# Row maxima carried to the second pass by 4-byte transfers, with the first pass eight key tiles ahead

### What is the reference?

```python
x = L0_attn_x                       # (4, 2048, 256), float32; 16 heads of 16
Q, K, V = x @ Wq + bq, x @ Wk + bk, x @ Wv + bv
scores = einsum('bqhd,bkhd->bhqk', Q, K) * 16 ** -0.5
scores = scores + slopes[:, None, None] * (key - query)      # ALiBi
out = einsum('bhqk,bkhd->bqhd', softmax(scores), V).reshape(4, 2048, 256) @ Wo + bo
x = layernorm(x + out)
x = layernorm(x + (gelu(x @ U1 @ V1 + b1) @ U2 @ V2 + b2))   # U1: 256x64, V1: 64x1024
```

### What was edited?

The turn on TensorE, its copy on ScalarE and the slot that they took in the score banks are gone. The split maxima (128 partitions of 32 numbers) are stored to a tensor in device memory, and after a wait for that store four transfers read them back element by element into the two rows. `SKEW` goes from 4 to 8. Of pass 1, 48 chunks instead of 40 run among the projections, half of them in batch 2 instead of all in batch 3, and the order of the transfers in that stage is changed to suit. ScalarE waits for free room in `probs` once for two key tiles instead of once for each.

```diff
-SKEW = 4
+SKEW = 8
+PAIRS_IN_VALUES = {2: (0, 2, 4, 6), 3: (0, 2, 4, 6)}
...
     def slot_of(head, b):
-        return 1 + head * (BLOCKS + 1) + b + (1 if b >= TURN_AT and head < BH - 1 else 0)
+        return head * BLOCKS + b
...
+    def early_pair(b, tile, group):
+        places = [(2, i, None) for i in range(1, QK, 2)] + [(2, None, i) for i in PAIRS_IN_VALUES[2]]
+        places += [(3, i, None) for i in range(1, QK, 2)] + [(3, None, i) for i in PAIRS_IN_VALUES[3]]
+        if (b, tile, group) not in places:
+            return []
+        n = 2 * places.index((b, tile, group))
+        return [divmod(n, CH), divmod(n + 1, CH)]
...
                 def load_max(head):
-                    sp.wait_ge(slot_read, read(turn_slot(head)))
+                    sp.wait_ge(max_split, head + 1)
+                    sp.dma_start(maxima[head], neg_parts[head % 2][:, :]).then_inc(max_stored, 16)
+                    sp.wait_ge(max_stored, 16 * (head + 1))
                     for j in range(NB):
                         a = j % 2 * 64
                         sp.dma_start(q2[head % 2][a + RM:a + R2, j // 2 * N:(j // 2 + 1) * N].rearrange("i (t q) -> i t q", q=P),
-                                     neg_rows[head % 2][j * 2 * RT:(j + 1) * 2 * RT, :]).then_inc(max_in[head % 2], 16)
+                                     maxima[head, :, j * 2 * RT:(j + 1) * 2 * RT].rearrange("q (i t) -> i t q", i=2),
+                                     allow_slow_non_contiguous=True).then_inc(max_in[head % 2], 16)
...
                 first_phase["load_next_x"](sp, 1)
                 first_phase["store_rows"](sp, 0)
-                first_phase["store_values"](sp, 0)
-                first_phase["load_next_x"](sp, 2)
-                first_phase["store_rows"](sp, 1)
                 load_rows(0)
                 load_rows(1)
                 sp.wait_ge(ones_set, 8)
                 store_parts(0)
+                first_phase["store_values"](sp, 0)
+                load_pass1(0)
+                first_phase["load_next_x"](sp, 2)
                 load_rows(2)
-                load_pass1(0)
+                store_parts(1)
+                load_pass1(1)
+                first_phase["store_rows"](sp, 1)
                 sp.wait_ge(ramps_in, 32)
                 load_pass2(0)
-                store_parts(1)
+                store_parts(2)
                 load_rows(3)
-                load_pass1(1)
-                store_parts(2)
                 first_phase["store_values"](sp, 1)
                 first_phase["load_next_x"](sp, 3)
-                for b in range(2, B):
-                    first_phase["store_rows"](sp, b)
-                    first_phase["store_values"](sp, b)
+                load_pass2(1)
+                first_phase["store_rows"](sp, 2)
+                first_phase["store_values"](sp, 2)
                 load_max(0)
-                during(0)
+                load_pass1(2)
+                first_phase["store_rows"](sp, 3)
+                first_phase["store_values"](sp, 3)
+                load_rows(4)
+                store_parts(3)
+                load_max(1)
...
-                def turn_max(head):
-                    pe.wait_ge(max_split, head + 1)
-                    if head == 0:
-                        pe.wait_ge(chunk_read, CH + FIRST + 1)
-                    else:
-                        wait_slot(turn_slot(head))
-                    nc.tensor.matmul(turned_max(head), neg_parts[head % 2][:, :], ident[:, :],
-                                     start=True, stop=True).then_inc(max_turned, 1)
...
-                        if t * NB + 2 * half == TURN_AT and head < BH - 1:
-                            turn_max(head + 1)
...
-                def copy_max(head):
-                    act.wait_ge(max_turned, head + 1)
-                    nc.scalar.copy(neg_rows[head % 2][:, :], turned_max(head)).then_inc(slot_read, 1)
+                def probs_free(tile):
+                    act.wait_ge(half_added, (tile + 1) * 2)
...
                     for t in range(NT):
-                        act.wait_ge(half_added, (head * NT + t + 1) * 2)
                         for half in range(2):
...
                             exp_block(head, t, 2 * half)
+                            if half == 1 and t % 2 == 1:
+                                probs_free(head * NT + t + 2)
                             exp_block(head, t, 2 * half + 1)
...
```

More of the change, by code:

```diff
@@ L266, with attention @@
 VH = N // 2
-TURN_AT = 13 * NB + 2
 FIRST = 2 * SKEW
-def attention(nc, ctx, pairs, rows, coarse, fine, ramps, alibi, v_rows, out_raw, identity_in):
+def attention(nc, ctx, pairs, rows, coarse, fine, ramps, alibi, v_rows, maxima, out_raw):
     def sb(name, shape, dt=F32):
@@ L292, in attention @@
     neg_parts = two(sb, "neg_parts", [P, 2 * NT])
-    neg_rows = two(sb, "neg_rows", [2 * NT, P])
-    ident = sb("ident", [P, P])
     out_sb = two(sb, "out_", [P, N])
@@ L314, in attention @@
     max_split = sem("max_split")
-    max_turned = sem("max_turned")
-    ident_in = sem("ident_in")
+    max_stored = sem("max_stored")
     block_made = sem("block_made")
@@ L439, in _ @@
                 first_phase["load_inputs"](sp)
-                sp.dma_start(ident[:, :], identity_in).then_inc(ident_in, 16)
                 for n in range(2):
@@ L486, in pass1_chunk @@
                         pe.wait_ge(pass1_in[par], landed(head, LOADS1))
-                    if head == 1 and c == FIRST:
-                        pe.wait_ge(slot_read, read(turn_slot(0)))
                     pe.wait_ge(chunk_read, head * CH + (c + 1))
@@ L554, in step, with chunk_pair @@
                         block_of(head, t, 2 * half + 1)
+                def chunk_pair(b, tile=None, group=None):
+                    for head, c in early_pair(b, tile, group):
+                        pass1_chunk(head, c)
                 pe.sem_inc(half_added, 2 * PR)
@@ L560, in _ @@
                         first_phase["project_tile"](pe, b, i)
-                        if b == B - 1:
-                            pass1_chunk(0, 2 * i)
-                            pass1_chunk(0, 2 * i + 1)
+                        chunk_pair(b, tile=i)
                     for i in range(VG):
                         first_phase["project_values"](pe, b, i)
[L566 to L571, removed]
+                        chunk_pair(b, group=i)
                 first_phase["free_banks"](pe)
@@ L611, in _ @@
                     first_phase["add_bias"](act, b)
-                copy_max(0)
                 for head in range(BH):
                     for t in range(NT):
-                        act.wait_ge(half_added, (head * NT + t + 1) * 2)
                         for half in range(2):
@@ L619, in _ @@
                                 copy_out(head - 1)
-                            if t * NB + 2 * half == TURN_AT and head < BH - 1:
-                                copy_max(head + 1)
                             exp_block(head, t, 2 * half)
+                            if half == 1 and t % 2 == 1:
+                                probs_free(head * NT + t + 2)
                             exp_block(head, t, 2 * half + 1)
@@ L642, in chunk, with chunk_pair @@
                         negate(head - 1)
+                def chunk_pair(b, tile=None, group=None):
+                    for head, c in early_pair(b, tile, group):
+                        chunk(head, c)
                 dve.sem_inc(chunk_read, 2)
@@ L646, in _ @@
                     first_phase["copy_xT"](dve, nc.vector.tensor_copy, b, 0)
-                    if b == B - 1:
-                        for c in range(CH):
-                            chunk(0, c)
+                    for i in range(QK):
+                        chunk_pair(b, tile=i)
                     for i in range(VG):
                         first_phase["add_value_bias"](dve, b, i)
-                        if b == B - 1 and i < FIRST // 2:
-                            chunk(1, 2 * i)
-                            chunk(1, 2 * i + 1)
+                        chunk_pair(b, group=i)
                 for c in range(FIRST, CH):
@@ L1117, in build @@
     v_rows = nc.dram_tensor("v_rows", [BH, P, NT * VW], F32).ap()
+    maxima = nc.dram_tensor("maxima", [BH, P, 2 * NT], F32).ap()
     out_raw = nc.dram_tensor("out_raw", [BH, P, N], F32).ap()
@@ L1123, in build @@
         pairs = [ctx.enter_context(nc.psum_tensor(f"pair{i}", [P, 2 * N], F32)) for i in range(4)]
-        out_stored, probs, attend = attention(nc, ctx, pairs, rows, coarse, fine, ramps, alibi, v_rows, out_raw, identity)
+        out_stored, probs, attend = attention(nc, ctx, pairs, rows, coarse, fine, ramps, alibi, v_rows, maxima, out_raw)
         first = projections(nc, ctx, pairs, x, {"q": wq, "k": wk, "v": wv}, {"q": bq, "k": bk, "v": bv}, rows, v_rows,
```

### What does the profiler show before the change?

The page is one execution under the profiler, slowest core; times in us unless marked ns, Lnnn a source line. Parts: engine busy times, 40 slices in busy tenths (PEclk is TensorE's granted clock), DMA queues, the critical chain, the costliest instruction groups (busy, mean ns, idle before and its releaser), DMA issues. The chain is left out here.

```text
span 3008.0 us, 66231 instructions
## 1 busy us (share of the span) xinstructions
PE 2902.7 (97%) x27008; PEld 1266.9 (42%) x27008; DVE 2647.6 (88%) x2644; ACT 2399.2 (80%) x4488; POOL 481.8 (16%) x494
## 2 busy tenths in 40 slices
PE   8877999999999999999999999999999999999997
PEld 5533333333334333433344343333334333335665
DVE  1167899999999999999999999999999999984776
ACT  2215899998999999999999999999999888895443
POOL 2101111111111111111111111111111111003443
PEclk9988999999999999999999999999999999999999
DMA  6473433333332333223333333333333233223441
GB/s 200 158 251 124 111 98 99 99 99 98 98 97 93 96 97 96 90 94 95 96 94 95 96 96 99 99 99 99 99 97 97 92 97 97 85 65 125 135 124 57
DMA packets 203572, 318.48 MB, mean 106 GB/s; under 512 B 24400, under 2 KB 135632, under 8 KB 194800
## 3 DMA queue, kind: packets, MB, share of 16 engines
q1 hardware_dynamic: 203280, 314.40, 33.5%
HBM read 203.69 MB, written 110.10 MB: 104 GB/s over the span
## 5 line engine op out<-in xcount | busy, mean ns | idle before, releaser
L639 DVE TENSOR_REDUCE b_chunk_max<-pair 128x1 f32<-128x1024 f32 x2048 | 2416.0, 1220 | 84.2 <-PE pair L493 74.3
L604 ACT ACTIVATE b_probs<-pair 128x512 f32<-128x512 f32 x4096 | 2191.3, 596 | 269.1 <-PE pair L520 265.7
L520 PE MATMUL pair<-b_q,b_k 54*128 54x512 f32 x4096 | 1347.9, 553 | 34.2 <-issue 18.6
L532 PE MATMUL pair<-b_probs,b_v 128*32 128x256 f32 x16384 | 1297.1, 391 | 0.0
L493 PE MATMUL pair<-b_k,b_q 54*128 54x512 bf16 x4096 | 799.3, 387 | 2.0 <-DVE b_chunk_max L639 1.1
L520 PEld LDWEIGHTS pair<-b_q,b_k 54*128 54x128 f32 x4096 | 627.8, 190 | 136.9 <-ACT b_probs L604 71.6
L532 PEld LDWEIGHTS pair<-b_probs,b_v 128*32 128x32 f32 x16384 | 329.2, 108 | 556.0 <-issue 523.3
L493 PEld LDWEIGHTS pair<-b_k,b_q 54*128 54x128 bf16 x4096 | 196.6, 93 | 824.0 <-issue 783.9
L687 POOL TENSOR_TENSOR b_neg_parts<-b_neg_max,b_zeros 128x16 fp32r<-128x16 f32 x64 | 14.3, 223 | 2202.6 <-DVE b_neg_max L633 2202.6
L245 DVE TENSOR_TENSOR a_v<-pair,a_bv_rows 128x256 f32<-128x256 f32 x64 | 23.9, 419 | 138.6 <-PE pair L203 81.6
L1059 ACT ACTIVATE b_probs<-pair,c_b_col 128x512 f32<-128x512 f32 x128 | 77.5, 687 | 61.4 <-PE pair L1020 60.2
(11 more groups left out here) (54 smaller groups left out, 918.2 us busy)
## 6 DMA issues: line engine op xcount, KB each, us to landing
fine_parts<-b_fine SPq DMA_DIRECT2D x64, 512.0 KB, 14.1
b_k<-fine_parts SPq DMA_DIRECT2D x128, 256.0 KB
rows<-a_full SPq DMA_DIRECT2D x16, 1024.0 KB
v_rows<-a_v SPq DMA_DIRECT2D x4, 4096.0 KB, 15.3
b_row<-rows SPq DMA_DIRECT2D x64, 256.0 KB, 14.1
coarse_parts<-b_coarse SPq DMA_DIRECT2D x64, 256.0 KB, 10.7
b_q<-coarse_parts SPq DMA_DIRECT2D x128, 128.0 KB
b_k<-coarse_parts SPq DMA_DIRECT2D x128, 128.0 KB
```

What stands on the lines that cost most here:

```text
L520: nc.tensor.matmul(scores2[slot % XB], exact(k2[par][a:a + R2, t * P:(t + 1) * P]), exact(q2[par][a:a + R2, j // 2 * N:(j // 2 + 1) * N]), ...
L532: last = nc.tensor.matmul(out_ps[32 * j:32 * j + VW, half * VH:(half + 1) * VH], v2[head % 2][:, t * VW:(t + 1) * VW], probs[:, t % PR, j ...
L604: nc.scalar.activation(probs[:, t % PR, j * N:(j + 1) * N], scores2[slot_of(head, b) % XB], ACT.Exp).then_inc(slot_read, 1)
L639: nc.vector.tensor_reduce(chunk_max[head % 2][:, c:c + 1], scores1[c % 2][:, :], AX.X, ALU.max).then_inc(chunk_read, 1)
```

### How fast was the old version?

| | |
|---|---|
| time, median of 3 runs | 3009.18 us (3008.57 to 3009.19) |
| profiled execution, its own time | 3009.84 us |
| its span | 3008.0 us |
| TensorE matmul busy | 2902.7 us (97%) |
| VectorE busy | 2647.6 us (88%) |
| ScalarE busy | 2399.2 us (80%) |
| GpSimd busy | 481.8 us (16%) |
| mean granted clock of TensorE | 0.989 |
| DMA packets; those under 512 B | 203572; 24400 |
| share of the 16 DMA engines taken by the SyncE queue | 33.5% |

### What was predicted before the run?

TensorE was taken to bound the steady part, and the path between heads to make a head last 50 us: 63 boundaries cost 720 us, less the 40 won, about 3,700 us, range 2,955 to 5,600.

### Faster or slower?

Change in run time: +18.1%.

| | time, median | ratio to the kernel before (95% interval) |
|---|---|---|
| kernel before | 3008.88 us | |
| changed kernel | 3555.76 us | 1.1815 (1.1789 to 1.1842) |

The changed kernel is 547 us slower. Its profiled execution has a span of 3556.5 us and a mean granted clock of 0.901, where the kernel before had 0.989.

The account below looks back on a forecast made before the run.

Parts of the forecast that it names:

- the time left: Between heads: maxima complete eight tiles or 19.3 us before the first block that needs them; 16 us left for the transfers.
- 49 to 50 forecast: Period of a head: 19.3 + 4 + 26 = 49 us or far more; 50 us used for the total.
- the 4 of the sum: Between heads: the 4 us in 19.3 + 4 + 26; split, store and its wait come before the transfers.
- the 26: Between heads: four 4-byte transfers on 2 DMA engines, 26 to 96 us; the low end went into the head's period.
- The first factor: Transfers between heads: 1,024 elements of 4 bytes cost 0.8 to 3.0 us in the kernel's one such load, to 128 partitions.
- the 8: Transfers between heads: two target rows use 2 DMA engines instead of 16, so one transfer costs 6.6 to 24 us.
- the way to the other side: Transfers between heads: spread over 16 engines, four take 3 to 12 us, no head waits, about 2,965 us; faster 0.27.
- The sum: Period of a head, 19.3 + 4 + 26 = 49 us; at 50 us, 63 boundaries cost 63 x 11.5 = 720 us.
- the hop: Store of the maxima: the hop to the queue, which with small transfers of 1.7 us gave about 3 us.
- 40 to 60 us: Whole kernel, time removed: at most 24 us of turns over 64 heads, plus most of 38 us among the projections.
- 38 us of standing at hand: Projections: TensorE stood 23.7 us before batch 2's values and 14.1 before pass 2's first block; most to be won back.

### Why the forecast of a slower kernel was right, and which of its steps were not

**The main cause.** The kernel became 547 us slower because the 4,096 row maxima of a head travel as 4,096 pieces of 4 bytes, which takes 19.5 us from the first issue to the first block that needs them, more than the time left. TensorE stands 8.0 us on average at each of 63 boundaries between heads. With the turn on TensorE put back alone, the same kernel took 2924.1 us: the transfers cost 632 us, and the rest of the change wins 85 us. With the number of pieces doubled and their results unused, it took 4692.5 us.

**Right: the time left, and where the cost falls.** The prediction set eight key tiles, 19.3 us, against a split, a store with its wait and the transfers, and said that this sum is the period of a head when it is too long. It is: 22.4 + 0.6 + 4.9 + 19.5 = 47.4 us in the trace, with 49 to 50 forecast. The total came so near because its terms missed both ways: the first 3.1 us above the 19.3, split and store 1.5 us above the 4 of the sum, the transfers 6.5 us below the 26. Of the 3.1 us, 1.3 are there with the turn put back too, where the maxima are split 20.6 us into a head; the rest goes with the slow clock.

**Wrong in size: the elements.** The prediction took 0.8 to 3.0 us for 1,024 elements from one small load, multiplied it by 8 for two DMA engines instead of 16, and got 26 to 96 us for the four (8 times 0.8 is 6.4 and not 6.6 us, which changes nothing). Measured are 19.5 us, of which about 16 are the elements: 4.0 ns each, by the run that moved twice as many. The first factor was about right at its upper end, 3.2 us for 1,024 elements in a store from 128 partitions; it was the 8 that failed, since into two rows they took only 1.3 times as long.

**Wrong in its reason: the number of DMA engines.** The time of the whole does not go with the elements to one engine. With single-row transfers the share of the 16 engines in use rose from 0.16 to 0.28, but the time fell only from 19.5 to 17.2 us (kernel 3443.1 us). With the elements in the store from 128 partitions they still cost 12.8 us, 3.1 ns each (3333.7 us). With half of the transfers on a second queue it was 24.9 us (3828.3 us), though the last 160 elements alone, which came beside the other queue's next loads, made 8.7 us of that. So the way to the other side that the prediction named, that elements spread over 16 engines land in 3 to 12 us and no head waits, does not open either: even the widest spread tried left a wait of 3.1 us. What is shown is a mean price for each piece, 3 to 4 ns, that more DMA engines bring down little and a second queue not at all. The engines set only the fastest pace: 170 elements in half a microsecond with transfers to two rows, on one queue or on two, 340 with single rows, 797 in the store. What makes most elements slower than that stays open.

**Missed: the clock.** The sum priced only the standing. Behind the standing TensorE runs with a granted clock of 0.50 (1.2 instead of 2.4 GHz). Over the 4.5 us shown that is, by estimate, a loss of 2.3 us. Against the kernel with the turn, busy time rose by 134 us, 2.1 us a head.

**Missed: the store in front.** It was priced at 3 us with the split and the hop and took 0.6 and 4.9. It was issued behind the 512 KB store of a later head's parts, whose landing takes 13.5 us; that this delayed it was not tested.

**Wrong in size: what the rest wins.** The prediction had 40 to 60 us, from the turns and the waits among the projections; measured are 85 us with the turns still there, and what the turns themselves cost no run shows. The head start is 24 us (first block at 228.6 instead of 253.0), with 38 us of standing at hand: 23.7 and 14.1 us went, but 10.7 and 2.1 us came. The larger part it did not see: ScalarE's wait for room in `probs` ahead of every key tile. There was always room, but with the wait in that place the tile's first exponential began 0.10 us after its block of scores instead of 0.04. It looked harmless, since TensorE was 99% busy. With that wait put back beside the turn the kernel took 2985.6 us instead of 2924.1, and a head 38.6 us instead of 37.6: the 0.06 us, at 952 of 1,024 tiles, are 57 of the 61 us. TensorE's busy share did not change (397.6 and 397.7 of 400 us): its modelled matmuls only overlap more, so a busy TensorE was not one at its peak.

**The sum.** 24 us won ahead of the heads, 61 won by the later wait, 632 lost by the transfers: 3008.9 - 24 - 61 + 632 = 3556 us, against 3555.8 measured. The 61 and the 632 are differences of measured kernels, so only the 24 is tested by this sum. That 3,700 was near is partly luck: the sum went by the lowest end of its price for the elements, which was still too dear, the gain was too small, and the slow clock was left out.

### What carries over to other kernels?

Count the pieces of a transfer, not its bytes: 16 KB in 4-byte elements took 19.5 us here and in runs of 512 bytes 2.3 us, so a turn of 0.38 us on TensorE is cheap beside a rearranged transfer. When two things are changed together, time one of them alone: here a gain of 85 us lay under a loss of 632. A wait that is always fulfilled can still cost time, if it stands between the last thing waited for and the work: 0.06 us a tile made nearly all of 61 us here, although the bottleneck engine showed 99% busy.

### What did the runs show of the hardware that was not expected?

- 4-byte pieces cost 4.0 ns each on average in loads to two rows and 3.1 ns in a store from 128 partitions. At their fastest 170 of them start in half a microsecond in transfers to two rows, 340 in transfers to one row in four runs, 797 in the store.
- Transfers of such pieces hold the queue that issues them: four took 12.0 us to issue, and the same four in long runs 1.1 us. On ScalarE's queue two held the engine for 6.9 us.
- Split over two queues the pieces start no faster, 170 in half a microsecond together. The last 160 of 4,096 took 8.7 us, 8 to 18 in each microsecond but the last, beside 10 to 38 packets of 4,096 bytes from the other queue.
- A wait of ScalarE for a semaphore that had long been reached put the next exponential 0.10 instead of 0.04 us behind the block of scores that it needs.
- A standing of 8.0 us of TensorE was followed by 4.5 us at a granted clock of 0.50.
